# Half the query and key products, and expert weights turned by transposes, in an eight-core stack of four attention and mixture layers

## The edit

1. Two heads per row tile: the query product makes two blocks j at once (heads of block 2b in rows 0 to 7 of a tile, of block 2b+1 in rows 8 to 15), so that there are two query products a turn instead of four. The key product also makes two blocks at once; ScalarE then writes them out twice with a 0/1 factor per row, which keeps one head of each pair, and GpSimd adds the fixed rows, now for the first attention layer too. GpSimd first copies the second head's columns of the weights beside the first's. The score products run over 21 rows instead of 13.
2. In the gated layer ScalarE spreads the routing weights along the free dimension into `spread`, and TensorE turns that by ten transposes a group. The `sel` matrix with its load, the turn of the weights and its copy out of PSUM go.
3. The turned tokens and the two query products get `psS` banks 3, 2 and 3, where they had 0, 0 and 1. They wait for the exponents of the turn before, and no longer for its projection; keys and values of the next layers are ordered by `KEYS_OUT`.
4. The order of two first loads is swapped, and the planned costs and the table of urgencies, and with them the order on every engine, are new.

```diff
-COPIES = 1
+COPIES = 2
+KEYS_OUT = (0, 1, 1, 2, 2, 2)
@@ GpSimd @@
+            def keys(w, j):
+                pool.wait_ge(s["k_biased"], NB * w + j // 2 + 1)
+                pool.wait_ge(s["keyrows_in"], 16 * 2)
+                cols = slice(j * GK, (j + 1) * GK)
+                pool.tensor_tensor(keys_of[w][:, cols], keys_of[w][:, cols], keyrows[:, 0:GK], ALU.add).then_inc(s["k_done"], 1)
+            def pair(name, w):
+                by_half = head_w(w, name).rearrange("p (a s r c) -> p a s r c", a=NB, s=2, r=4)
+                return pool.tensor_copy(by_half[:, :, 0, :, HD:2 * HD], by_half[:, :, 1, :, HD:2 * HD])
@@ ScalarE @@
+            load(act, first, "first", FIRST["ctxT"].start, FIRST_N, "first_in")
@@
             def queries(w, g):
-                for j in range(2):
-                    last = act.activation(q[:, j * P:(j + 1) * P], psS[:, 0, j * P:(j + 1) * P], ACT.Identity, bias=q_bias[w][:, g, j:j + 1])
-                last.then_inc(s["q_ready"], 1)
+                act.activation(q[:, 0:P], psS[:, 2, 0:P], ACT.Identity, bias=q_bias[w][:, g, 0:1]).then_inc(s["q_ready"], 1)
+            def keys(w, a):
+                for j in range(2 * a, 2 * a + 2):
+                    last = act.activation(keys_of[w][:, j * GK:(j + 1) * GK], ps_keys(a), ACT.Identity, bias=k_bias[w][:, j:j + 1],
+                                          scale=of_half[:, j % 2:j % 2 + 1])
+            def spread_comb(g, c):
+                act.wait_ge(s["comb_ready"], turn_f(1, g) + 1)
+                if c < 2:
+                    src, n = comb[g][:, c * E8:(c + 1) * E8], P // 2
+                else:
+                    src, n = comb[g][:, E16:E16 + 1], 2 * P
+                dst = spread[g][:, c * 4 * P:c * 4 * P + src.shape[1] * n]
+                copy_out(dst.rearrange("p (e k) -> p e k", k=n), bcast(src, n), "spread_ready")
@@ VectorE @@
-                cols = HALVES[1]
-                dve.tensor_tensor(by(q[:, cols], 2), by(psS[:, 1, 0:2 * P], 2), bcast(q_bias[w][:, g, 2:4], P), ALU.add).then_inc(s["q_ready"], 1)
+                dve.tensor_scalar(q[:, P:2 * P], psS[:, 3, 0:P], q_bias[w][:, g, 1:2], None, ALU.add).then_inc(s["q_ready"], 1)
@@
-            def shift(w, g, n):
+            def shift(w, g):
-                cols = HALVES[n]
-                dve.tensor_tensor(by(q_shift[:, cols], 2), by(q[:, cols], 2), over(ps_max, 2), ALU.subtract).then_inc(s["q_shifted"], 1)
+                dve.tensor_tensor(by(q_shift[:, :], NB), by(q[:, :], NB), over(ps_max, NB), ALU.subtract).then_inc(s["q_shifted"], 1)
@@ TensorE @@
-            def keys(w, n):
+            def keys(w):
                 if w:
-                    pe.wait_ge(s["project_done"], turn_a(w - 1, 0) + 1)
-                for j in range(2 * n, 2 * n + 2):
-                    last = mm(ps_keys(j), head_w(w, "wk")[:, j * P:(j + 1) * P], ctxT)
-                last.then_inc(s[f"k_ps{n}"], 1)
+                    pe.wait_ge(s["probs_ready"], 2 * KEYS_OUT.index(w))
+                for a in range(NB):
+                    mm(ps_keys(a), head_w(w, "wk")[:, 2 * a * P:(2 * a + 1) * P], ctxT).then_inc(s["k_ps"], 1)
@@
             def heads_front(w, g):
+                keys_read(a)
                 if a:
-                    pe.wait_ge(s["project_done"], a)
+                    pe.wait_ge(s["probs_ready"], 2 * a)
                 pe.transpose(ps_xqT, tok(xq, g), ident).then_inc(s["xqT_ps"], 1)
-            def queries(w, g, n):
+            def queries(w, g):
-                for j in range(2):
-                    last = mm(psS[:, n, j * P:(j + 1) * P], head_w(w, "wq")[:, (2 * n + j) * P:(2 * n + j + 1) * P], tok(xqT, g))
-                last.then_inc(s["q_ps"], 1)
+                for b in range(NB):
+                    mm(psS[:, 2 + b, 0:P], head_w(w, "wq")[:, 2 * b * P:(2 * b + 1) * P], tok(xqT, g)).then_inc(s["q_ps"], 1)
@@
-                        last = mm(psS[:, r, j * KEYS:(j + 1) * KEYS], q[head_rows(r), j * P:(j + 1) * P], keys_of[w][head_rows(r), at:at + KEYS])
+                        last = mm(psS[:, r, j * KEYS:(j + 1) * KEYS], q[head_rows(r), j // 2 * P:(j // 2 + 1) * P], keys_of[w][head_rows(r), at:at + KEYS])
@@
             def weigh(g, c):
-                pe.wait_ge(s["combT_ready"], turn_f(1, g) + 1)
+                pe.wait_ge(s["spread_ready"], g * WEIGHS + c + 1)
                 for m in range(4 * c, min(4 * c + 4, CH1)):
-                    last = mm(psH[:, (c + 1) % 2, (m - 4 * c) * P:(m - 4 * c + 1) * P], sel[:, m * P:(m + 1) * P], combT[g][:, :])
+                    last = pe.transpose(psH[:, (c + 1) % 2, (m - 4 * c) * P:(m - 4 * c + 1) * P], spread[g][:, m * P:(m + 1) * P], ident)
```

More of the change, by code:

```diff
@@ L127, in steps, with keys_and_values @@
     last = None
[L129 to L138, removed]
+    def keys_and_values(w, last, free):
+        last = add("tensor", "keys", w, cost=0.845, after=[k_pair[w], arrive["first"], last], rank=3)
+        read = [add("scalar", "keys", w, a, cost=0.7, after=[last, kb[w]], rank=4) for a in range(NB)]
+        k_read[w] = read[-1]
+        k_done[w] = [add("pool", "keys", w, j, cost=0.65, after=[read[j // 2], arrive["keyrows"]], rank=4) for j in range(NJ)][-1]
+        last = add("tensor", "values", w, cost=0.66, after=[turned_rows, free, wvc, arrive[f"heads{w}"], arrive["first"], last], rank=4)
         v_done[w] = add("vector", "values", w, cost=0.73, after=[last], rank=5)
-    keys_and_values(0, None)
+    keys_and_values(0, None, None)
+    chain["k"], chain["exp"] = k_read[0], None
     def attention(w, g):
-        a = (w, g)
+        a, turn = (w, g), G * w + g
         stats = add("vector", "heads_stats", *a, cost=0.43, after=[x_done[g]], rank=0)
@@ L148, in attention @@
         bo = add("pool", "heads_bias", *a, cost=0.43, after=[ap], rank=4)
-        fr = add("tensor", "heads_front", *a, cost=0.11, after=[ap, chain["project"]], rank=0)
+        fr = add("tensor", "heads_front", *a, cost=0.11, after=[ap, chain["exp"], chain["k"]], rank=0)
         fc = add("scalar", "heads_front", *a, cost=0.27, after=[fr], rank=0)
-        qu = [add("tensor", "queries", *a, n, cost=0.447, after=[fc, arrive[f"wq{w}"], v_done[w], chain["v"]], rank=0) for n in range(2)]
-        q = [add("scalar", "queries", *a, cost=0.5, after=[qu[0], qb], rank=0), add("vector", "queries", *a, cost=0.36, after=[qu[1], qb], rank=0)]
-        mm = add("tensor", "maxima", *a, cost=1, after=q + [k_done[w, 0], k_done[w, 1], chain["k"]], rank=0)
+        qu = add("tensor", "queries", *a, cost=0.447, after=[fc, q_pair[w], chain["k"]], rank=0)
+        q = [add("scalar", "queries", *a, cost=0.27, after=[qu, qb[w]], rank=0), add("vector", "queries", *a, cost=0.2, after=[qu, qb[w]], rank=0)]
+        mm = add("tensor", "maxima", *a, cost=1.02, after=q + [k_done[w], v_done[w], chain["v"], chain["project"]], rank=0)
         scored = [add("vector", "maxima", *a, n, cost=1.08, after=[mm], rank=0) for n in range(2)]
         mt = add("tensor", "shift", *a, cost=0.11, after=scored, rank=0)
-        sh = [add("vector", "shift", *a, n, cost=0.335, after=[mt], rank=0) for n in range(2)]
-        sc = add("tensor", "scores", *a, cost=1, after=sh, rank=0)
+        sh = [add("vector", "shift", *a, cost=0.335, after=[mt], rank=0)]
+        sc = add("tensor", "scores", *a, cost=1.02, after=sh, rank=0)
         for n in range(2):
@@ L165, in attention @@
         x_done[g] = add("vector", "project", *a, cost=0.32, after=[pr, bo], rank=0)
[L166 to L170, removed]
+        chain["project"], chain["exp"] = x_done[g], ex
+        for n in range(1, HEAD_LAYERS):
+            if KEYS_OUT.index(n) == turn + 1:
+                keys_and_values(n, ex, iv)
+                chain["k"], chain["v"] = k_read[n], v_done[n]
     def front(i, g):
@@ L220, in gated @@
         fc, we = front(i, g)
-        combined = chain["m"]
+        spread = [add("scalar", "spread", g, c, cost=0.63 if c < 2 else 0.4, after=[we], rank=2) for c in range(WEIGHS)]
         t, h, read, swished = {}, {}, {}, {}
@@ L261 @@
[L261 to L268, removed]
@@ L293 @@
-    ('scalar', 'keys', 1, 1): 13, ('scalar', 'keys', 2, 0): 12, ('scalar', 'keys', 2, 1): 7, ('scalar', 'queries', 0, 0): 20,
-    ('scalar', 'queries', 0, 1): 29, ('scalar', 'queries', 1, 0): 29, ('scalar', 'queries', 1, 1): 29, ('scalar', 'queries', 2, 0): 11,
-    ('scalar', 'queries', 2, 1): 27, ('scalar', 'window_align', 0): 0, ('scalar', 'window_align', 1): 7, ('scalar', 'window_exp', 1): 9,
-    ('scalar', 'window_front', 0): 9, ('scalar', 'window_front', 1): 6, ('scalar', 'window_gauss'): 10, ('scalar', 'window_keys'): 6,
@@ new lines @@
+    ('pool', 'pair_keys', 0): 3, ('pool', 'pair_keys', 2): 6, ('pool', 'pair_queries', 0): 19, ('pool', 'pair_queries', 1): 2,
+    ('pool', 'pair_queries', 2): 0, ('pool', 'post_root', 0): 28, ('pool', 'post_root', 1): 13, ('pool', 'query_bias', 0): 29,
```

(109 more changed lines are left out.)

367 lines of the change are left out of this document (161 added, 206 removed).

## What the kernel has to compute

```python
def cross_attention(q, k, v, tau, delta, ...):          # layers 1, 2 and 3: 16 heads of 8
    qh = (q @ Wq.T + bq).reshape(B, L, H, E)
    kh = (k @ Wk.T + bk).reshape(B, S, H, E)
    vh = (v @ Wv.T + bv).reshape(B, S, H, E)
    scores = jnp.einsum('blhe,bshe->bhls', qh, kh)
    scores = scores * tau[:, None, None, :] + delta[:, None, None, :]
    a = jax.nn.softmax(scale * scores, axis=-1)
    out = jnp.einsum('bhls,bshd->blhd', a, vh).reshape(B, L, D)
    return out @ Wo.T + bo

def gated(x, ...):                                      # layer 1's second half: 16 experts of 64 and a shared one of 256
    gates = jax.nn.softmax(xt @ Wg.T, axis=-1)
    scores, inds = jax.lax.top_k(gates, 2)
    scores = scores / jnp.sum(scores, axis=-1, keepdims=True)
    h = jax.nn.silu(g) * u
    ...                                                 # y: the two chosen experts by their scores
    shared = jax.nn.silu(xt @ Ws_gate.T) * (xt @ Ws_up.T) @ Ws_down.T
    y = y + jax.nn.sigmoid(xt @ Wsg.T) * shared

x = x + windowed_attention(ctx, ln(x), ...); x = x + experts_0(ln(x))   # 8 experts of 512, GELU
x = x + cross_attention(ln(x), ctx, ...);    x = x + gated(ln(x))
x = x + cross_attention(ln(x), ctx, ...);    x = x + experts_2(ln(x))   # 8 experts of 512, ReLU
x = x + cross_attention(ln(x), ctx, ...);    x = x + experts_3(ln(x))   # 8 experts of 512, GELU
```

## Baseline

| | before |
|---|---|
| time, median of 3 runs (lowest to highest) | 181.41 us (180.51 to 182.52) |
| time of the profiled execution | 178.96 us |
| its span on the slowest core (all cores: 176.1 to 177.2) | 177.2 us |
| TensorE products busy (x1910) | 169.3 us, 96% |
| TensorE weight loads busy | 158.5 us |
| VectorE, ScalarE, GpSimd busy | 88.1, 87.5, 37.1 us |
| share of TensorE in the chain that ended last | 81% |
| mean granted TensorE clock | 1.000 |

### One profiled run, no edit

How to read it: one execution, slowest core, us unless ns; L and a number is a source line. 1 busy time by engine, 2 the same in 40 slices (tenths; PEclk the granted TensorE clock), 3 DMA queues, 4 the chain that set the end, 5 groups by cost and what they waited for, 6 DMA issues and landing times.

```text
span 177.2 us, 4933 instructions; the slowest of 8 cores (176.1 to 177.2 us)
## 1 busy us (share of the span) xinstructions
PE 169.3 (96%) x1910; PEld 158.5 (89%) x1910; DVE 88.1 (50%) x280; ACT 87.5 (49%) x239; POOL 37.1 (21%) x106
## 2 busy tenths in 40 slices
PE   7898999999999989998999999999999799999993
PEld 7787999999999979787999999999999799899992
DVE  3669123438167993587764545336353363351211
ACT  2265666463996504224226573655838426634230
POOL 2763204210013801230026300150013200012000
PEclk9999999999999999999999999999999999999999
DMA  6899999999703993000000000000000000000000
GB/s 99 251 275 337 315 314 349 330 346 364 270 7 122 363 333 141 4 0 4 0 4 0 0 4 4 0 0 6 0 6 0 0 4 0 4 0 19 0 0 15
DMA packets 3510, 18.98 MB, mean 107 GB/s; under 512 B 528, under 2 KB 1696, under 8 KB 2592
## 3 DMA queue, kind: packets, MB, share of 16 engines
q1 hardware_dynamic: 3056, 18.23, 31.7%
q10 hardware_dynamic: 432, 0.45, 1.3%
HBM read 18.55 MB, written 0.13 MB: 105 GB/s over the span
## 4 chain that ended last, share of the span: by engine, by line
PE 81%; DVE 7%; POOL 3%; issue 3%; ACT 2%; DMA 2%; DVEq 0%; ACTq 0%; POOLq 0%
PE psY L1168 29%; PE psH L1168 28%; PE psS L1168 21%; DMA x<-in_x 2%; ACT hT L902 2%; PE psM L1168 1%; DVE m_pad L1047 1%; DVE gated_h L1141 1%; DVE gated_h L1133 1%; POOL rstd_window L715 1%; PE psM L1324 1%; PE psS L1244 1%; PE psM L1335 1%; POOL oh L752 0%; POOL oh L753 0%
## 5 line engine op out<-in xcount | busy, mean ns | idle before, releaser
L902 ACT ACTIVATE hT<-psH,small 128x128 f32<-128x128 f32 x128 | 36.4, 371 | 24.0 <-PE psH L1168 20.1
L1168 PE MATMUL psY<-moeA,hT 128*128 128x128 f32 x256 | 35.9, 281 | 0.7 <-DVE x L1110 0.6
L1168 PE MATMUL psH<-xnT,moeA 128*128 128x128 f32 x256 | 34.3, 277 | 0.5 <-ACT xnT L804 0.4
L1168 PEld LDWEIGHTS psY<-moeA,hT 128*128 128x128 f32 x256 | 31.5, 191 | 2.2 <-ACT hT L898 0.8
L1168 PEld LDWEIGHTS psH<-xnT,moeA 128*128 128x128 f32 x256 | 31.1, 192 | 1.2 <-ACT xnT L804 0.6
L1110 DVE SCALAR_TENSOR_TENSOR x<-psY,comb,x 128x128 f32<-128x128 f32 x32 | 11.1, 347 | 30.4 <-PE psY L1168 25.3
L715 POOL TENSOR_TENSOR rstd_experts<-mv_experts,half 128x1 f32<-128x1 f32 x8 | 4.4, 554 | 73.8 <-DVE mv_experts L951 73.8
L1168 PE MATMUL psY<-moeB,hT 128*128 128x128 f32 x128 | 18.3, 282 | 0.1
L898 ACT ACTIVATE hT<-psH 128x512 f32<-128x512 f32 x16 | 9.6, 597 | 17.1 <-PE psH L1168 17.1
L1168 PE MATMUL psH<-xnT,moeB 128*128 128x128 f32 x128 | 17.2, 277 | 0.0
L1168 PEld LDWEIGHTS psY<-moeB,hT 128*128 128x128 f32 x128 | 15.8, 191 | 1.3 <-issue 0.4
(11 more groups left out here) (168 smaller groups left out, 247.2 us busy)
## 6 DMA issues: line engine op xcount, KB each, us to landing
moeA<-in_moe SPq DMA_DIRECT2D x4, 1024.0 KB, 12.6
moeB<-in_moe SPq DMA_DIRECT2D x1, 4096.0 KB, 35.6
moeA<-in_moe SPq DMA_DIRECT2D x1, 4096.0 KB, 16.7
gated_w<-in_gated SPq DMA_DIRECT2D x1, 1920.0 KB, 26.3
heads<-in_heads SPq DMA_DIRECT2D x3, 516.0 KB, 18.9
heads<-in_heads SPq DMA_DIRECT2D x3, 256.0 KB, 26.3
sel<-in_sel SPq DMA_DIRECT2D x1, 640.0 KB, 21.0
first<-in_first ACTq DMA_DIRECT2D x1, 245.0 KB, 4.6
```

The costliest lines, as they stand in the source:

```text
L902: last = act.activation(dst[:, cols], bank[:, cols], ACT.Relu if i == 2 else ACT.Gelu, bias=b1)
L1168: return pe.matmul(o, l, r, start=start, stop=stop)
```

## Forecast, written ahead of the run

TensorE was taken as the bound: query 2.7, key 2.4, weight spreading 2.2 and two turns 0.3 us make 7.6, less 1.3 for idle places leaves 6.3; 181.4 less 6.3 is 175.1 us, range 172.3 to 178.6 us.

## Measured

Change in run time: -3.0%.

| | before | after |
|---|---|---|
| time, median (lowest to highest), 4 runs each | 181.01 us (180.51 to 182.52) | 176.00 us (175.45 to 176.12) |
| ratio, 95% interval | | 0.970 (0.964 to 0.977) |
| span of the profiled execution, slowest core (all cores) | 177.2 us (176.1 to 177.2) | 174.2 us (171.7 to 174.2) |
| TensorE products busy | 169.3 us, x1910 | 161.8 us, x1850 |
| VectorE, ScalarE, GpSimd busy | 88.1, 87.5, 37.1 us | 87.6, 87.6, 43.4 us |

In some executions a single core runs 2.5 to 5 us longer at a mean clock of 0.98 to 0.99, or a whole die runs slower; the times of the experiments leave the latter out. Ten executions of the kernel before in which no core ran long took 178.3 to 179.2 us, 178.7 us in the median, so against those the change gains less than the table says, 2.7 us.

A forecast was written before the change was run, and what follows sets the result against it.

The forecast's parts named there:

- TensorE bounds the kernel, and the instructions count: Whole kernel: TensorE is busy 169.3 of 177.2 us, so removing its instructions saves 7.6 us before deductions.
- the pace of the chain: TensorE products in close succession: 0.11 us per half product of 128 columns, 0.20 us per one of 240.
- A transpose costs no more than a half product: Spreading the routing weights: 40 instructions become 20 single-instruction transposes, saving 20 times 0.11 us, 2.2 us.
- What does not reach the end: First layer's keys, idle TensorE around 57 to 63 us, and ScalarE's spreading copies: 1.3 us taken off the saving.
- The extra copies on GpSimd and ScalarE: Added copies fit into idle time, these engines being busy 37.1 and 87.5 us; no cost counted.
- The earlier front counts for nothing: Attention: earlier front and queries shorten its chain, but TensorE had other work beside it; 0 us counted.
- The sum: Whole kernel: 7.6 us less 1.3 us leaves 6.3 us; 181.4 less 6.3 is 175.1 us.
- The rival: Late key path and spreading copies: TensorE waits 1.5 us in six attention turns, ending at 183 us; slower by over 1%: 0.04.

## Review

### Why the prediction was right, and where it missed

**Main cause.** The kernel got faster because TensorE is its limit and has 60 instructions fewer (24 of the query products, 12 of the key products, 20 that spread the routing weights, and four others), 1850 for 1910, while one instruction of an expert's first product lasts 277 ns in both. With the query and key products issued twice and the transposes replaced by products again, in the new order and with the new banks, the kernel took 182.1 us, against 176.6 us for the changed kernel beside it, and from the first expert tokens to the end 162.2 us, against 156.7 us without them and 162.5 us before the change. What lies ahead of those tokens is called the opening here, the rest is behind it. That leaves 0.3 us for all the rest taken together: the order of work, the banks, the changed waits, and two turns of the routing weights and two idle products fewer.

**TensorE bounds the kernel, and the instructions count: right.** The prediction priced the removed instructions by the pace of the chain, 0.11 us for a half product of 128 columns and 0.20 us for one of 240, not by the 281 and 370 ns that one lasts in the table of groups. Issuing the query products, and the key products of the second and third attention layers, twice cost 3.9 us behind the opening for 32 instructions, and the paces gave 4.2. By the means of one instruction it would have been 24 times 0.281 and 8 times 0.370 us, 9.7 us.

**A transpose costs no more than a half product: wrong by a little.** Replacing the 20 transposes by products with the identity, 40 instructions, cost 1.7 us, where 2.2 us was in the sum. Eight transposes in a row take 1.14 us of the chain, 0.14 us each. The page "TensorE: Matmul & The Clock Gate" of the Trainium skill says in its Part 4 that for a bf16 transpose SBUF access latency dominates. This case has f32 alone and no run here shows what bounds a transpose; it shows the 0.14 us.

**What does not reach the end: about right behind the opening, wrong in it.** The prediction took 1.3 us off 7.6 us for idle places and the first layer's keys, and left 6.3 us. Behind the opening 5.8 us arrived. But the opening, which the prediction took to hide some of the saving and to lose nothing, became 2.3 us longer: the first expert tokens were copied at 16.1 us instead of 13.8 us. The step that failed is the new order of work, to which the prediction gave no cost there. The extra copies on GpSimd and ScalarE, which it let "fit into idle time", did fit. The loss begins with one VectorE instruction. The window mask of the second group, a tensor-scalar operation on f32 in SBUF, took 1.3 to 2.7 us by core instead of 0.28 us, as it now met GpSimd's 2.7 us clearing of the value buffers. On five of the eight cores the gap on TensorE was followed by the 1.2 GHz level (a granted clock of 0.50) for about 3 us; three with a similar gap kept 1.00. With that mask moved ahead of the clearing, and nothing else, the kernel took 172.8 us, 3.8 us less than the 176.6 us beside it, the first tokens came at 13.9 us, and the mean clock was at least 0.998 on every core, with all the extra copies in place.

Two pages of the Trainium skill bear on this. "VectorE: DVE Perf Modes" gives the tensor-scalar operation on f32 in SBUF a doubled rate ("The perf-mode tier table") by way of both SBUF ports ("Mode 2×_2P — use both read ports for one tensor"), and "GPSIMD Engine Reference" says under "Key points" that GpSimd "Shares its SBUF interfaces with VectorE — contention with DVE instructions in a 2-port perf mode or with two SBUF inputs." The trace agrees for the first kind, 2.72 us beside the clearing and 0.28 us without it. For the second kind it does not: before the change an operation on `align` and `gauss`, both in SBUF, ran at 10.56 us within the same clearing and took 0.34 us, as it does outside it. For an operation of that kind beside a clearing, which reads nothing, the measurement decides.

**The earlier front counts for nothing: wrong in this order.** With each attention turn's tokens waiting for the projection of the turn before again, the kernel took 177.4 us, 0.8 us more than the 176.6 us beside it, and the stretch behind the opening 158.1 us, 1.4 us more. TensorE waited 1.0 us for that projection in the second turn, and on three of the eight cores its clock was at the lower level for some microseconds afterwards. The prediction said that TensorE has other work there; in the new order the first two turns follow one another, and it has not. Since order, banks and waits together are worth at most 0.3 us, the freed front seems to be what lets this order break even, and not a gain of its own.

**The sum.** The prediction's 175.1 us and the measured 176.0 us agree partly by luck. The gain behind the opening was 0.5 us less than forecast, the opening cost 2.3 us that were not forecast, and on the other side the forecast subtracts from 181.4 us, a median 2.7 us above the 178.7 us that the kernel before takes when no core runs long. From 178.7 us the same 6.3 us would have ended at 172.4 us; the changed kernel took 176.0 us, and 172.8 us with the mask moved. By the median core the span fell by 3.8 us, from 176.4 to 172.6 us. The rival, that the key path and the spreading copies come late and TensorE waits 1.5 us in each attention turn, did not happen: on the slowest core, behind the first 18 us, its longest wait was 0.6 us.

### What to carry to other kernels

Where one engine is busy nearly all the time, price what is taken off it by its share of the chain of waits, where it runs back to back, and not by the mean duration of one instruction, which overlaps with its neighbours. Look at the few places where that engine does have gaps as closely as at the sum: a reordering that costs nothing by the counts can set a VectorE operation beside a GpSimd one that holds it, and a gap of 1 to 2.5 us on TensorE can be followed by some microseconds at half clock. Compare all cores, cut at one event: before the change the stretch behind the opening agreed to 0.5 us between the cores of one execution, while the spans differed by 1.1 us and the times of four executions by 2.0 us.

### What the runs showed of the hardware

- A tensor-scalar operation of 120 f32 columns in SBUF that met three GpSimd clearings of 0.95 us each, back to back, ended only where the second or the third of them ended: up to 2.80 us against 0.28 us without them. Where the same operation on the first group met GpSimd's work on `gauss` (0.64 us) it took 0.60 us. Beside the clearings a reduction (0.28 us), a reciprocal (0.16 us) and operations with two input tensors (0.34 us) ran at their usual times.
- On the slowest core of the changed kernel TensorE was busy for 0.46 us between 8.8 and 11.6 us, and the granted clock was 0.62 over 13 to 17 us. On the three cores that kept the clock at 1.00 the mask took 1.34, 1.80 and 2.51 us, so the length of the mask alone does not tell. In the run in which the front waits for the projection, a wait of 1.0 us among other gaps was followed by 0.50 from 57 us on at one core and from 59 us on at two, and by no change at the other five.
- f32 transposes in a row took 0.14 us each, half products 0.11 to 0.12 us.
